# One block inversion of a delta-net kernel: turned blocks in place of a second product, and a new order of all steps

### What is the reference?

```python
def step(S, inp):
    qt, kt, vt, bt, gt = inp
    S = S * jnp.exp(gt)[..., None, None]
    kv = jnp.einsum('bhk,bhkv->bhv', kt, S)
    delta = (vt - kv) * bt[..., None]
    S = S + jnp.einsum('bhk,bhv->bhkv', kt, delta)
    ot = jnp.einsum('bhk,bhkv->bhv', qt, S)
    return (S, ot)
...
x = x + ga * _L0_attn_ref(h, ...)
h = _layernorm(x, axis=-1) * (1 + cb) + sb
x = x + gb * _L0_ffn_ref(h, ...)
```

### Which lines change?

In the first merge, `first_merge_T` makes the lower blocks in transposed form from `xs` and `tt32`, and `first_merge_N` made the same blocks once more in normal form. `first_merge_N` goes, with the two subtractions on DVE that used it; in its place DVE turns the whole of `tt32` into `tn32` with one transpose by blocks of 32. The spreading of the 16 x 16 blocks over block columns (multiplication by the 0/1 mask `parity`), which was two tensor-tensor instructions on POOL, becomes three copies with a scale on ACT; the half of `tn32` that the first product needs comes first, and the transpose on DVE that it rests on goes first too. The other half of `tn32` is written by the transpose of the result. The semaphore `blocks_ok` is split into `near_ok`, `blocks_ok` and `xs_ok`. All marks in `M`, and so the order of all steps of the delta net on every engine, are new; below are only a few of them.

```diff
@@ -313,50 +313,50 @@
 P = 12
 LAG = 16
-    key1_mm=(-11.4924, -16.61, 4.4394, 4.1691), key2_mm=(6.3522, 4.8574, 5.4596, 5.4974),
-    sel_mm=(10.2542, 9.8037, 9.2954, 9.2879), x1_mm=(14.1842, 13.9307, 14.181, 13.6031),
-    y10_mm=(14.7013, 14.8013, 14.7531, 14.6644), y11_mm=(-29.2893, -8.8543, 0.0183, -3.6116),
-    x20_mm=(15.0756, 15.5674, 15.3354, 15.7089), x21_mm=(5.6163, 2.8776, 0.9972, 13.9029),
-    sel_out=(8.5005, 10.1833, 9.7697, 9.664), x1_out=(13.8173, 14.3628, 14.4399, 14.0409),
-    substitute=(5.2996, 9.2379, 0.8035, 8.7594), sub_step=(-34.0761, 0.3596, 0.961, 0.4338),
-    expand=(-84.8255, -34.5465, -33.7544, -84.0392), o_square=(2.8157, 2.2174, 4.3495, 23.6459),
+    key1_mm=(-37.3267, -24.6614, -15.8707, -2.3526), key2_mm=(6.7147, 5.2608, 5.1793, 6.0367),
+    sel_mm=(10.2022, 8.8677, 9.0107, 9.0845), x1_mm=(14.261, 13.7145, 14.2493, 13.9891),
+    x20_mm=(14.8362, 15.3457, 15.4991, 16.5356), x21_mm=(-48.4765, -2.7204, -46.6964, -5.3965),
+    sel_out=(8.9807, 9.1421, 9.3686, 9.6265), x1_out=(2.7654, 3.9789, 15.8129, 6.1329),
+    substitute=(-16.2111, 9.8576, -6.8362, 8.8115), sub_step=(-63.8609, 0.2254, 1.7401, 0.6136),
+    expand=(-78.1725, -11.6807, -2.065, -62.5098), o_square=(2.3478, 5.0948, 7.1896, 17.5032),
+    sec_out=(25.7061, 46.3814, -22.7863, 0), y1_mm=(14.7067, 14.0925, 15.2452, 15.481),
+    near_out=(14.54, 13.8824, 13.866, 14.7344), blocks_out=(-30.3706, -56.5921, -79.6686, -38.5858))
...
@@ -468,7 +468,7 @@
             ring += [(B + 2 * n + M[f"key{k}_mm"][u], "key", u, 3 * n + k) for k in range(3)]
             ring += [(B + 2 * n + M[f"kk{r}_mm"][u], "kk", u, 2 * n + r) for r in range(2)]
         ring += [(B + M["sel_mm"][u], "sel", u, 0), (B + M["x1_mm"][u], "x1", u, 0)]
-        ring += [(B + M[f"y1{m}_mm"][u], "y1", u, m) for m in range(2)]
+        ring += [(B + M["y1_mm"][u], "y1", u, 0)]
         ring += [(B + M[f"x2{m}_mm"][u], "x2", u, m) for m in range(2)]
         ring += [(B + M[f"y2{m}_mm"][u], "y2", u, m) for m in range(2)]
     for g in range(CHUNKS):
...
@@ -506,7 +506,7 @@
         elif kind == "x1":
             eng.wait_ge(x1_ok, u + 1)
         elif kind == "y1":
-            eng.wait_ge(y1_ok, 3 * u + (1 if n == 0 else 3))
+            eng.wait_ge(y1_ok, 2 * u + 1)
         elif kind == "x2":
             eng.wait_ge(x2_ok, 2 * u + n + 1)
         elif kind == "turn":
...
@@ -614,7 +614,7 @@
 
             def first_merge(u):
                 o = bank("x1", u, 0)
-                pe.wait_ge(blocks_ok, 3 * u + 2)
+                pe.wait_ge(near_ok, u + 1)
                 emptied(pe, "x1", u, 0)
                 for k in range(SU):
                     for q in range(4):
@@ -625,7 +625,8 @@
             def first_merge_T(u):
                 o = bank("y1", u, 0)
                 pe.wait_ge(x1_ok, u + 1)
-                pe.wait_ge(blocks_ok, 3 * (u + 1))
+                pe.wait_ge(blocks_ok, 2 * u + 1)
+                pe.wait_ge(xs_ok, u + 1)
                 emptied(pe, "y1", u, 0)
                 for k in range(SU):
                     for q in range(4):
@@ -633,20 +634,9 @@
                                       start=True, stop=True)
                 m.then_inc(y1_ps, 1)
 
-            def first_merge_N(u):
-                o = bank("y1", u, 1)
-                pe.wait_ge(x1_ok, u + 1)
-                pe.wait_ge(blocks_ok, 3 * (u + 1))
-                emptied(pe, "y1", u, 1)
-                for k in range(SU):
-                    for q in (0, 2):
-                        m = pe.matmul(o[quarter[q], k * BASE:(k + 1) * BASE], tt32[quarter[q], k, :], xs[quarter[q], k, 0:BASE],
-                                      start=True, stop=True)
-                m.then_inc(y1_ps, 1)
-
             def second_merge(u, m):
                 o = bank("x2", u, m)
-                pe.wait_ge(y1_ok, 3 * (u + 1))
+                pe.wait_ge(y1_ok, 2 * (u + 1))
                 emptied(pe, "x2", u, m)
                 for k in range(12):
                     for s in range(2):
@@ -680,7 +670,7 @@
                     elif kind == "x1":
                         first_merge(u)
                     elif kind == "y1":
-                        (first_merge_T, first_merge_N)[n](u)
+                        first_merge_T(u)
                     elif kind == "x2":
                         second_merge(u, n)
                     elif kind == "turn":
...
@@ -925,12 +915,23 @@
                         a.wait_ge(y2_ps, 2 * u)
                     a.activation(a16[:, :, :, :].rearrange("p i b j -> p (i b j)"), bank("sel", u, 0)[:, :],
                                  ACT.Copy).then_inc(a16_ok, 1)
+                    yield P * u + M["near_out"][u]
+                    a.wait_ge(flip_ok, 2 * u + 1)
+                    a.activation(tn32[:, :, 0:BASE], tnT[:, :, 0:SU].rearrange("p i g -> p g i"), ACT.Copy,
+                                 scale=t.parity[:, 0:1]).then_inc(near_ok, 1)
+                    for h in (1, 0):
+                        yield P * u + M["blocks_out"][u]
+                        a.wait_ge(flip_ok, 2 * (u + 1))
+                        if u:
+                            a.wait_ge(diag_act, 2 * u)
+                        a.activation(tt32[:, :, BASE * h:BASE * (h + 1)], ttT[:, :, 0:SU].rearrange("p i g -> p g i"), ACT.Copy,
+                                     scale=t.parity[:, h:h + 1]).then_inc(blocks_ok, 1)
                     yield P * u + M["x1_out"][u]
                     a.wait_ge(x1_ps, u + 1)
                     a.activation(xs[:, :, 0:BASE], bank("x1", u, 0)[:, 0:SU * BASE].rearrange("p (g i) -> p g i", g=SU),
                                  ACT.Copy, scale=t.parity[:, 1:2]).then_inc(x1_ok, 1)
                     yield P * u + M["diagonal"][u]
-                    a.wait_ge(y1_ok, 3 * (u + 1))
+                    a.wait_ge(y1_ok, 2 * u + 1)
                     if u >= 2:
                         a.wait_ge(u_ps, 2 * HALF * (u - 1))
                     for h in range(2):
@@ -1126,19 +1127,19 @@
                 for u in range(UNITS4):
                     yield P * u + M["flip"][u]
                     ve.wait_ge(sub, SUBS * (u + 1))
+                    ve.transpose(tnT[:, :, :].rearrange("p j g -> p j g"),
+                                 t16[:, :, :, :].rearrange("p i b j -> p j b i")).then_inc(flip_ok, 1)
                     ve.transpose(ttT[:, :, :].rearrange("p i g -> p (i g)"),
                                  t16[:, :, :, :].rearrange("p i b j -> p (i b j)")).then_inc(flip_ok, 1)
-                    ve.transpose(tnT[:, :, :].rearrange("p j g -> p j g"),
-                                 t16[:, :, :, :].rearrange("p i b j -> p j b i")).then_inc(flip_ok, 1)
                     yield P * u + M["y1_out"][u]
-                    ve.wait_ge(y1_ps, 2 * (u + 1))
+                    ve.wait_ge(y1_ps, u + 1)
                     d = tt32[:, :, BASE:32]
                     ve.tensor_tensor(d, d, bank("y1", u, 0)[:, 0:SU * BASE].rearrange("p (g i) -> p g i", g=SU),
                                      ALU.subtract).then_inc(y1_ok, 1)
-                    for q in (0, 2):
-                        d = tn32[quarter[q], :, 0:BASE]
-                        ve.tensor_tensor(d, d, bank("y1", u, 1)[quarter[q], 0:SU * BASE].rearrange("p (g i) -> p g i", g=SU),
-                                         ALU.subtract).then_inc(y1_ok, 1)
+                    ve.wait_ge(y1_ok, 2 * u + 1)
+                    ve.wait_ge(blocks_ok, 2 * (u + 1))
+                    ve.transpose(tn32[:, :, :].rearrange("p g i -> p (g i)"),
+                                 tt32[:, :, :].rearrange("p g i -> p (g i)")).then_inc(y1_ok, 1)
 
             def residuals(g):
                 u, c = divmod(g, HALF)
...
@@ -1316,16 +1315,9 @@
                         link(g_.tensor_tensor(o, bc(a16[:, j + 1:, :, j:j + 1], *ish), bc(t16[:, j:j + 1, :, 0:w], *ish), ALU.mult))
                         link(g_.tensor_tensor(T, T, o, ALU.subtract))
                     yield P * u + M["expand"][u]
-                    if u:
-                        g_.wait_ge(diag_act, 2 * u)
+                    g_.wait_ge(near_ok, u + 1)
                     g_.wait_ge(flip_ok, 2 * (u + 1))
-                    for dst, turned in ((tt32, ttT), (tn32, tnT)):
-                        g_.tensor_tensor(dst[:, :, :].rearrange("p g (b i) -> p g b i", b=2),
-                                         bc(turned[:, :, 0:SU].rearrange("p i g -> p g i").unsqueeze(2), 128, SU, 2, BASE),
-                                         bc(t.parity[:, :].unsqueeze(1).unsqueeze(3), 128, SU, 2, BASE),
-                                         ALU.mult).then_inc(blocks_ok, 1)
-                    g_.wait_ge(blocks_ok, 3 * u + 2)
-                    g_.memset(xs[:, :, BASE:32], 0.0).then_inc(blocks_ok, 1)
+                    g_.memset(xs[:, :, BASE:32], 0.0).then_inc(xs_ok, 1)
 
             def scan():
                 for g in range(CHUNKS):
```

(61 more changed lines are left out.)

### Where does the old version spend its time?

How to read it: one execution, slowest core, us unless ns; L and a number is a source line. 1 busy time by engine, 2 the same in 40 slices (tenths; PEclk the granted TensorE clock), 3 DMA queues, 4 the chain that set the end, 5 groups by cost and what they waited for, 6 DMA issues and landing times. The chain is left out here.

```text
span 3053.0 us, 75788 instructions
## 1 busy us (share of the span) xinstructions
PE 2377.0 (78%) x31979; PEld 1557.6 (51%) x32011; DVE 1836.9 (60%) x3872; ACT 1439.9 (47%) x2495; POOL 1047.2 (34%) x1381
## 2 busy tenths in 40 slices
PE   3788886879678888687957888768795788876888
PEld 1466665336346656523635666652363556665245
DVE  3666555766457564585555666458555557636845
ACT  3455542762444553285245455338424545533742
POOL 2554553200145554410034555440003556444000
PEclk7799887899779888899977898779997779887999
DMA  2000000010000000001000000000100000000010
GB/s 58 2 2 2 2 2 1 1 54 1 9 2 2 2 2 3 1 1 54 1 8 2 2 2 2 3 1 1 54 1 9 2 2 2 3 2 1 1 54 8
DMA packets 35724, 27.83 MB, mean 9 GB/s; under 512 B 5022, under 2 KB 34726, under 8 KB 35366
## 3 DMA queue, kind: packets, MB, share of 16 engines
q1 hardware_dynamic: 35366, 22.75, 2.7%
HBM read 20.65 MB, written 2.10 MB: 7 GB/s over the span
## 5 line engine op out<-in xcount | busy, mean ns | idle before, releaser
L1054 DVE SCALAR_TENSOR_TENSOR conv_acc<-conv_ps,taps,conv_acc 128x506 f32<-128x506 f32 (+2 forms) x576 | 427.9, 744 | 129.9 <-ACT conv_acc L846 118.9
L1624 DVE TENSOR_REDUCE row_max<-max_ps 128x2 f32<-128x1024 f32 x256 | 303.8, 1221 | 41.5 <-PE max_ps L1481 39.6
L1608 ACT ACTIVATE probs<-sT_ps 128x512 f32<-128x512 f32 x512 | 268.4, 614 | 53.1 <-PE sT_ps L1505 53.0
L561 PE MATMUL conv_ps<-hT,w_kqv 128*128 128x512 f32 x384 | 252.6, 745 | 9.4 <-DVE conv_acc L1054 5.2
L1863 ACT ACTIVATE gate_silu<-gate_ps 128x512 f32<-128x512 f32 x144 | 85.5, 597 | 265.4 <-PE up_ps L1802 264.1
L846 ACT ACTIVATE conv_acc<-conv_ps,taps 128x512 f32<-128x512 f32 x192 | 131.5, 685 | 156.6 <-PE conv_ps L561 155.9
L577 PE MATMUL work_ps<-ident,conv_out 128*128 128x128 f32 x768 | 141.9, 315 | 70.6 <-ACT conv_out L863 48.9
L1183 DVE TENSOR_TENSOR o_sq<-work_ps,mod_rows 128x128 f32<-128x128 f32 x64 | 18.6, 290 | 288.9 <-PE work_ps L790 288.9
L1505 PE MATMUL sT_ps<-q_T,k_T 64*128 64x512 bf16 x512 | 159.1, 401 | 41.5 <-ACT probs L1608 29.1
L1341 POOL TENSOR_TENSOR o_var<-o_var,minus_half 128x6 f32<-128x6 f32 x64 | 125.6, 1962 | 184.6 <-DVE o_var L1174 184.6
L1266 POOL TENSOR_TENSOR seg_rhs<-g,tri 128x512 f32<-128x512 f32 x48 | 50.3, 1048 | 396.5 <-DVE g L1025 241.7
(11 more groups left out here) (347 smaller groups left out, 5634.3 us busy)
## 6 DMA issues: line engine op xcount, KB each, us to landing
gate_up_w<-in_L_ffn_e_gate SPq DMA_DIRECT2D x4, 1024.0 KB, 5.5
gate_up_w<-in_L_ffn_e_up SPq DMA_DIRECT2D x4, 1024.0 KB, 7.9
down_w<-in_L_ffn_e_down SPq DMA_DIRECT2D x8, 512.0 KB, 8.7
x<-in_L_attn_hidden_states SPq DMA_DIRECT2D x10, 256.0 KB, 3.9
out<-h_ffn SPq DMA_DIRECT2D x16, 128.0 KB, 2.5
w_kqv<-in_L_attn_Wv SPq DMA_DIRECT2D x1, 768.0 KB
wg<-in_L_attn_Wg SPq DMA_DIRECT2D x1, 768.0 KB
wo<-in_L_attn_Wo SPq DMA_DIRECT2D x1, 768.0 KB
```

What stands on the lines that cost most here:

```text
L561: pe.matmul(conv(b), t.w[:, w * 128:(w + 1) * 128], t.hT[:, :, PAD + start:PAD + start + N], start=True, stop=True).then_inc(conv_ps, 1)
L1054: ve.scalar_tensor_tensor(out=ac[:, b % 2, :, d:N], in0=conv(b)[:, :, 0:N - d], scalar=t.taps[:, w, j:j + 1], in1=ac[:, b % 2, :, d:N], op ...
L1608: a.activation(pt[:, M % PR, e, :], score_bank("score", n)[:, :], ACT.Exp).then_inc(exp_ok, 1)
L1624: v.tensor_reduce(mx[:, s, q, h:h + 2], mb[u % 2][:, :, :], AX, ALU.max).then_inc(max_ok, 1)
```

### How long did it take before?

| | before |
|---|---|
| median of 3 runs | 3049.96 us (3049.11 to 3058.96) |
| the profiled execution: its time, its span | 3054.62 us, 3053.0 us |
| PE, busy over the span | 2377.0 us, 78% |
| DVE | 1836.9 us, 60% |
| ACT | 1439.9 us, 47% |
| POOL | 1047.2 us, 34% |
| first pass, delta net, 20 to 530 us: PE / DVE / ACT / POOL busy | 377.70 / 304.25 / 232.25 / 239.82 us |
| first pass, attention and experts, 530 to 780 us | 213.81 / 162.01 / 128.47 / 22.16 us |

### What did the forecast say?

The prediction took PE, nearest to full in the delta net, to set most of the time. It summed 45 us for PE plus 10 for POOL less 5 for ScalarE to 50 us gained: 3000 us, range 2945 to 3045.

### Faster or slower?

The kernel now needs 1.3% less time.

| | before | after |
|---|---|---|
| median | 3050.29 us (3049.11 to 3058.96) | 3008.74 us (3002.21 to 3020.12) |
| ratio, 95% interval | | 0.9867 (0.9844 to 0.9891) |
| the profiled execution, span | 3053.0 us | 3005.2 us |
| delta net, four passes | 1965.5 us | 1899.1 us |
| attention, four passes (code not changed) | 513.9 us | 530.3 us |

The change makes the kernel 1.3% faster, 41.6 us between the medians of four runs each. The last four rows are taken from the two traces, each stage from the first matmul of its own to the first of the next; the 48 us before the first pass are the rest. They show more than the total does: the stage that was changed lost 66.4 us, and 16.4 us were given back in a stage whose code is the same.

A forecast was written before the change was run, and what follows sets the result against it.

The forecast's parts named there:

- What bounds the stage: Delta-net stage: no engine is full, PE comes nearest (83.75 us busy in one unit), and its work or waits mostly show.
- The product's price: First merge's second product on PE: removing it saves 4.2 us per unit, 67 us over 16, two thirds counted: 45 us.
- POOL's freed time: 32 spreading multiplications of 1.9 us (60.5 us) leave POOL before the first merge; with earlier blocks counted as 10 us gained.
- ScalarE's copies: Three spreading copies per unit on ScalarE, 0.6 us each, 28 us in all; 5 us taken off for delaying its evictions.
- The turn on VectorE: On DVE a turn of 768 columns, estimated at 1.07 us, replaces two subtractions of 543 ns: nothing gained.
- The new order: New order of every delta-net step: no row prices it, so it only widens the range.
- The rival that had been feared: New order puts a waiting step first on an in-order engine: 5 us in each of 16 units, 3080 us; slower 0.10.

### Why was the prediction right, and where a step missed?

The kernel took 3008.74 us where 3000 had been forecast in a range of 2945 to 3045, 41.6 us less than before where 50 had been forecast. The main cause is the one named, PE's second product. With the old order kept and only the product replaced by the turn on VectorE, the kernel went from 3049.28 to 3000.49 us (ratio 0.984, 0.982 to 0.986). With the old order, the turn and the spreading on ScalarE, but as many small products added as had been removed, it stayed at 3056.35 us (1.0025).

Old or new order, spreading on POOL or on ScalarE, and the second product there or gone make eight kernels, and all were run. The stages are read from one trace of each:

| order | spreading | second product | median us | ratio | delta net us | PE busy in it | attention us |
|---|---|---|---|---|---|---|---|
| old | POOL | there (before) | 3050.29 | 1 | 1965.5 | 1499.8 | 513.9 |
| old | POOL | gone | 3000.49 | 0.984 | 1907.5 | 1448.2 | 516.2 |
| old | ScalarE | there | 3056.35 | 1.0025 | 1952.2 | 1478.8 | 522.3 |
| old | ScalarE | gone | 2996.65 | 0.9805 | 1901.5 | 1444.8 | 519.2 |
| new | POOL | there | 3115.53 | 1.0209 | 2031.9 | 1532.5 | 517.0 |
| new | POOL | gone | 3052.53 | 1.0007 | 1966.9 | 1484.0 | 514.8 |
| new | ScalarE | there | 3105.78 | 1.0179 | 2000.7 | 1534.0 | 526.4 |
| new | ScalarE | gone (after) | 3008.74 | 0.9867 | 1899.1 | 1454.9 | 530.3 |

(With the spreading on ScalarE, "there" is the same number of small products with unused results. A step for which an order had no mark was given one by hand.) Point by point:

- **What bounds the stage.** The forecast said that no engine is full but PE comes nearest, and that what PE executes mostly shows in the time. In the old order that held closely: with the product alone removed, PE's busy time fell from 2377.0 to 2326.5 us and its idle time by 4.9 us, which is the whole 55.4 us of the span. It isn't the whole rule of the stage. When the spreading went back to POOL in the new order, the delta net grew by 67.8 us, of which only 29.1 are busy time of PE and 38.7 its idle time: there a wait set the time.
- **The product's price.** It had been put at 4.2 us per unit, two matmul runs and the hole between them, so 67 us, of which two thirds were counted: 45 us. Measured 48.8 us. The size was right, the way to it partly luck. The unit read was dearer than the mean: over all 16 units the product's row has 47.1 us of busy time and 9.7 us of holes, 56.8 us or 3.6 per unit. Nearly all of that showed in the span (55.4 us), so the two thirds, for which there was no row, made up for a unit that was too dear. The price is also one of the clock: in the trace before, the granted clock is 0.50 in every run of this product.
- **The order of the other steps decides what a part is worth.** Putting the same product's work back cost 97 us in the new order (3105.78 against 3008.74 us), and 60 us in the old (3056.35 against 2996.65). In the delta net the new order costs 48 to 66 us with any old part in it, and nothing once all parts are new. So it suits these parts alone; which of its places does that, and how much of it lies at the steps placed by hand, is not shown.
- **The spreading, 10 us for POOL's freed time less 5 us for ScalarE's copies.** The two terms can't be told apart by these runs; their sum of 5 us can. With the product gone and the old order, moving the spreading from POOL to ScalarE took the kernel from 3000.49 to 2996.65 us, 3.8 us by the medians, but these are from two chips: by the ratios it is 0.984 against 0.9805, 11 us, and their intervals overlap (0.982 to 0.986, 0.9771 to 0.984). In the traces the delta net got 6.0 us shorter. So the sum had the right size, as far as it is resolved. It is far from the 60.5 us of POOL's multiplications, and the trace before could have said so, in the row of the product that waits for the spreading (idle time before it and what ended it, over all 16 units):

```profile
L621 PE MATMUL work_ps<-inverse_work,systems 32*32 32x16 f32 x3072 | 31.7, 181 | 30.3 <-issue 22.2 <-POOL inverse_work L1323 8.1
```

PE waited 8.1 us for POOL there. The price holds for that order only: in the new one PE waited 47.0 us for the same multiplications, and the kernel took 44 us more.

- **ScalarE's copies.** They had been taken at 0.6 us, from a copy of the same size out of PSUM. They took 0.96 us, 44.4 us in all 48 instead of 28. What differs is the source: these read SBUF with a step of 32 elements (128 bytes), the other reads PSUM without a step. The Trainium skill, page "SBUF — State Buffer", section "Door 1: The DMA port swizzle", says that SBUF has lines of 16 bytes and that each access to a new line costs extra; the trace agrees in sign (960 ns against 577), though no run here varies the step alone, or the memory. The 16 us that were missed did not make the kernel slower in the old order, where the move to ScalarE cost nothing.
- **The turn on VectorE.** Estimated at 1.07 us, it took 0.98 (979 ns); two subtractions of 0.54 us went. VectorE's total stayed the same (1836.9 and 1837.0 us), as forecast.
- **The new order, the step that failed.** It had been left without a price, to widen the range only. It is worth nothing in the delta net (1899.1 us in the trace with it, 1901.5 us without), and the kernel without it was faster: 2996.65 us, ratio 0.9805 (0.9771 to 0.984), against 3008.74 us, 0.9867 (0.9844 to 0.9891). So the new parts alone brought 56 us against the kernel before beside them (3053.07 us), near the 50 forecast, and the order gave back 12 us by the medians or 19 by the ratios. The rival that had been feared, a waiting step ahead of a needed one at 5 us in each unit, does not show in the delta net as a whole. The order did move waits: in it PE waited 9.4 us for the turn on VectorE, with the same parts in the old order 0.6 us:

```profile
L643 PE MATMUL work_ps<-inverse_work,systems 32*32 32x32 f32 x1536 | 33.8, 207 | 10.2 <-DVE inverse_work L1141 9.4 <-issue 0.6
```

- **Where the 12 us went.** In the profiled executions the kernel with the new parts and the old order spent 519.2 us in attention, the one after 530.3 us, and before it was 513.9 us. Attention's code is the same in all three. That is shown, and the 11.1 us are more than the 9.4 us between the two spans. Why is open. The new order alone does not do it: with the spreading on POOL it had 514.8 and 517.0 us there. All four kernels with the spreading on POOL lie at 513.9 to 517.0 us and all four with it on ScalarE at 519.2 to 530.3, the two in the new order highest. So the longer attention came together with ScalarE's spreading copies, and most of it with these and the new order; with one trace of each and no mechanism seen, it is a pattern and not a cause.

Two stretches of the first pass show what happens in attention. Before (start:end, length, busy us by engine; the granted clock, the share of full speed that TensorE's clock was given, is the third number from the right):

```profile
core 0: us, PE busy (x) PEld busy (x) DVE busy (x) ACT busy (x) POOL busy (x), PEclk, DMA share, GB/s
585.00:595.00 10.00, 9.10 (x68) 2.28 (x60) 9.02 (x13) 7.94 (x16) 0.00 (x0) 1.00 0.01 2
...
655.00:665.00 10.00, 6.77 (x44) 1.47 (x44) 0.00 (x0) 6.95 (x14) 0.09 (x1) 1.00 0.01 2
```

After, the stretches at the same distance from the start of attention (535.7 us before, 521.6 us after):

```profile
570.90:580.90 10.00, 9.52 (x64) 2.21 (x56) 8.09 (x12) 6.78 (x13) 0.00 (x0) 0.83 0.01 2
...
640.90:650.90 10.00, 8.68 (x36) 1.28 (x35) 0.00 (x0) 6.87 (x15) 0.00 (x0) 0.66 0.01 2
```

Before, the clock stood at its full level in both stretches; after, it was at the lower one for a part of each, and PE got through 64 and 36 matmuls instead of 68 and 44. The Trainium skill, page "TensorE: Matmul & The Clock Gate", section "What's actually happening", has the array's clock at one of two levels only, 1.2 or 2.4 GHz; a value of 0.66 over 10 us is then a mix of both, and the trace has stretches at 0.50 and at 1.00 beside it. A lack of work ahead of the fall is not what sets them apart: in the 10 us ahead of each stretch PE was busy 8.76 and 7.83 us in the kernel before, and 8.48 and 8.51 us in the one after, at the full level in all four. What made the clock fall stays open.

### What carries over to other kernels?

An engine at 78% can be the bound of a stage with fixed orders. Test it by what happens to its idle time when work is taken away: with the product alone gone the idle time nearly stayed (4.9 us of 55.4) and the span fell by the busy time. Where the idle time moves as well, as with the spreading in the new order (38.7 of 67.8 us), a wait is the bound.

Price a move off another engine by who waited for it, in the row of the one that waits (8 us here, for 4 to 11 measured), not by the length of what is moved (60 us). The price holds while the order stays: in the new order the same multiplications held PE for 47 us.

Run a new order once with the old parts, and the new parts once with the old order. The two are often made together, and the one that is credited may be the one that costs.

### What did the runs show of the hardware that had not been expected?

- **The same code, 126.5 to 133.5 us.** A pass of attention has 752 matmuls in every kernel here. Its length and its granted clock go together: 126.5 us at 0.95, 129 to 130 us at 0.93 or 0.94, 130.6 us at 0.91 (new parts with the old order, first pass), 133 to 133.5 us at 0.89 or 0.90. In the kernel after, 16.4 of the 66.4 us gained in the delta net were given back in this stage.
- **Half the matmuls, the same time.** Before, the product that was removed had 1536 small matmuls on two of the four quarters of the partitions and was busy 47.1 us; the one that stayed (the same blocks in transposed form) had 3072 on all four and was busy 42.1 us. In the timelines, 192 on four quarters took 1.78 us, 9 ns apart. On two quarters 58 took 1.78 us and 51 took 1.56 us, both 31 ns apart, but 44 took only 0.84 us, 19 ns apart. The granted clock in these stretches tells them apart: it was 1.00 for the 192 and the 44, and 0.50 for the 58 and the 51. On four quarters at 0.50 the trace before has 102 in 1.58 us, 15 ns apart. So at either level the matmuls on two quarters stood twice as far apart as those on four, and at the lower level 1.6 times as far as at the full one. The removed product was dear in the trace before for both reasons: two quarters, and all its runs at 0.50. The Trainium skill, page "TensorE: Matmul & The Clock Gate", section "Measured speedup vs the span model", counts about 4 ns for each further tile that runs beside the others; here the least was 9, on four quarters at the full clock.
- **Holes inside runs of small matmuls.** Between two pieces of one and the same product PE waited for nothing but issue: 1.18 us before, 2.10 us with the product put back. In the three products of the first merge they came to 64.9 us before (22.2, 33.0 and 9.7), and to 49.1 us in the two that were left when only the product went. From before to after the instruction queue went from 262 packets and 4.29 MB to 250 and 4.10 MB, 16 KB less for each packet less. That the holes are the loading of instructions fits this, but no run here shows it. The Trainium skill, page "Runtime: NRT & Kernel Launch", section "Instruction fetch mechanics", says that instructions come in blocks of 16 KiB, 256 of them, and that this is mostly hidden behind the issue; where they are issued 9 to 31 ns apart, holes of this length were seen.
